# Transposing DMAs, three buffers deep, in place of TensorE's transposes of the normalized x

### Which function is being tuned?

```python
x = x + _layernorm(_L0_attn_ref(_layernorm(x), ...))   # this change acts in the first layer norm and in q, k, v
x = x + _layernorm(_L0_ffn_ref(_layernorm(x), ...))

def _L0_attn_ref(x, W_w, W_b, proj_w, proj_b, ln_g, ln_b, rpb):
    qkv = x @ W_w.T + W_b                        # x [2048, 1024] on a core; 16 heads of 64
    ...                                          # causal softmax with a relative bias, times v
    y = x + (o @ proj_w.T + proj_b)
    return layernorm(y) * ln_g + ln_b

def _weight_quant(w):                            # gate, up and down weights, 4096 x 1024 each
    scale = 1.0 / clip(mean(abs(w)), 1e-5)
    return clip(round(w * scale), -1, 1) / scale
def _L0_ffn_ref(x, w_gate, w_up, w_down):        # _bitlinear also quantizes its input rows to 8 bits
    return _bitlinear(silu(_bitlinear(x, w_gate)) * _bitlinear(x, w_up), w_down)
```

### Which lines change?

The eight TensorE transposes of a tile and ScalarE's eviction go. SyncE issues a transposing DMA from `xn_bf` straight into `xn_fm` instead, in its loop over x tiles: the transposition of tile t-4, then the load of tile t, then a weight block; the last four transpositions follow the loop. `xn_bf` has three buffers, and `norm_x` waits for the transposition three tiles back. The identity matrix and its load go.

```diff
-            ("xn_bf", [128, 2, D], ...)
+            ("xn_bf", [128, 3, D], ...)
+        def turned(E, t):
+            E.wait_ge(l_xtr[t % 3], 16 * (t // 3 + 1))
 # sync_program
+            def transpose_x(t):
+                E.wait_ge(v_xn, t + 1)
+                E.dma_start(out=xn_fm[:, :, t * 128:(t + 1) * 128], in_=xn_bf[:, t % 3, :], transpose=True
+                            ).then_inc(l_xtr[t % 3], 16)
             for t in range(4, NT):
-                E.wait_ge(v_xn, t - 3)
+                transpose_x(t - 4)
                 E.dma_start(out=x_sb[:, t % 4, :], in_=x_in[t * 128:(t + 1) * 128, :]).then_inc(l_x[t % 4], 16)
                 load_block(t - 4)
+            for t in range(NT - 4, NT):
+                transpose_x(t)
 # gpsimd_program
-            E.dma_start(out=id_bf[:], in_=id_in).then_inc(l_id, 16)
 # tensor_program
-            def transpose_x(t):
-                E.wait_ge(v_xn, t + 1)
-                ...
-                for c in range(8):
-                    mm = E.transpose(ps_tr[t % 2][:, c * 128:(c + 1) * 128], xn_bf[:, t % 2, c * 128:(c + 1) * 128], id_bf[:])
-                mm.then_inc(t_xtr, 1)
             def values(t):
-                E.wait_ge(a_xtr, t + 1)
+                turned(E, t)
             def small(n):
                 if a == 0:
-                    E.wait_ge(a_xtr, 4 * f + 4)
+                    for t in range(4 * f, 4 * f + 4):
+                        turned(E, t)
             for t in range(NT):
-                transpose_x(t)
 # vector_program
             def norm_x(t):
-                if t >= 2:
-                    E.wait_ge(t_xtr, t - 1)
+                if t >= 3:
+                    turned(E, t - 3)
 # scalar_program
-                E.wait_ge(t_xtr, t + 1)
-                E.activation(xn_fm[:, :, t * 128:(t + 1) * 128], ps_tr[t % 2][:].rearrange("p (a b) -> p a b", a=8),
-                             AF.Identity, scale=1.0).then_inc(a_xtr, 1)
```

More of the change, by code:

```diff
@@ L121, in build @@
     wdT = din("wdT", [INNER, D])
-    id_in = din("id_in", [128, 128])
     j_in = din("j_in", [128, 64])
@@ L139, in build @@
         v_own, a_own, p_own = sem("v_own"), sem("a_own"), sem("p_own")
-        l_const, l_id, l_j, v_set, l_bv, l_rpb = (sem("l_const"), sem("l_id"), sem("l_j"), sem("v_set"), sem("l_bv"),
+        l_const, l_j, v_set, l_bv, l_rpb = (sem("l_const"), sem("l_j"), sem("v_set"), sem("l_bv"),
                                                   sem("l_rpb"))
         l_x, v_mvx, p_rsx, v_xn = sems("l_x", 4), sem("v_mvx"), sem("p_rsx"), sem("v_xn")
-        t_xtr, a_xtr, l_wv, t_v, v_v = sem("t_xtr"), sem("a_xtr"), sem("l_wv"), sem("t_v"), sem("v_v")
+        l_xtr, l_wv, t_v, v_v = sems("l_xtr", 3), sem("l_wv"), sem("t_v"), sem("v_v")
         l_wqk, t_sm, a_sm = sems("l_wqk", 2), sem("t_sm"), sem("a_sm")
@@ L182, in build @@
         e0 = region(16512, [
-            ("id_bf", [128, 128], BF16, 2), ("j_bf", [128, 64], BF16, 2), ("ones_bf", [128, 64], BF16, 2),
+            ("j_bf", [128, 64], BF16, 2), ("ones_bf", [128, 64], BF16, 2),
             ("wrow", [128, 3, 128], F32, 4), ("wb_sb", [128, 24], F32, 4), ("wbq_sb", [128, 8], F32, 4),
@@ L201, in build @@
                          ("c1", [128, 2, D], BF16, 2), ("stage", [128, 4, D], F8, 1)])
-        region(e4, [("xn_bf", [128, 2, D], BF16, 2), ("bv_bc", [128, D], F32, 4)])
+        region(e4, [("xn_bf", [128, 3, D], BF16, 2), ("bv_bc", [128, D], F32, 4)])
         e6 = region(e5, [("mask_sb", [128, 128], F32, 4)])
@@ L211, in build @@
         region(offset["gu"], [("gu_i", [128, INNER], I32, 4)])
-        (id_bf, j_bf, ones_bf, wrow, wb_sb, wbq_sb, neghalf, mask_sb) = (place[n] for n in (
-            "id_bf", "j_bf", "ones_bf", "wrow", "wb_sb", "wbq_sb", "neghalf", "mask_sb"))
+        (j_bf, ones_bf, wrow, wb_sb, wbq_sb, neghalf, mask_sb) = (place[n] for n in (
+            "j_bf", "ones_bf", "wrow", "wb_sb", "wbq_sb", "neghalf", "mask_sb"))
         (mvx, rsx, nbx, st6, wacc, wsum, mw, th, nth) = (place[n] for n in (
@@ L231, in build @@
             ps_v = [psum(m, f"ps_v{i}", [128, D]) for i in range(2)]
-            ps_tr = [psum(m, f"ps_tr{i}", [128, D], BF16) for i in range(2)]
+            ps_unused = psum(m, "ps_unused", [128, D])
             ps_sm = [psum(m, f"ps_sm{i}", [128, 512]) for i in range(2)]
@@ L486, in tensor_program @@
         def tensor_program(E):
-            E.wait_ge(l_id, 16)
             E.wait_ge(v_set, 1)
-            def transpose_x(t):
-                E.wait_ge(v_xn, t + 1)
-                if t >= 2:
-                    E.wait_ge(a_xtr, t - 1)
-                for c in range(8):
-                    mm = E.transpose(ps_tr[t % 2][:, c * 128:(c + 1) * 128], xn_bf[:, t % 2, c * 128:(c + 1) * 128], id_bf[:])
-                mm.then_inc(t_xtr, 1)
             def values(t):
@@ L566, in weigh_values @@
                 if kt == 0:
-                    if quarter == 0:
-                        E.wait_ge(a_xtr, NT)
-                    else:
+                    if quarter:
                         E.wait_ge(a_ln, quarter)
@@ L661, in norm_x @@
                 E.wait_ge(p_rsx, t + 1)
-                if t >= 2:
-                    E.wait_ge(t_xtr, t - 1)
-                E.tensor_scalar(xn_bf[:, t % 2, :], x_sb[:, t % 4, :], mvx[:, t, 0:1], rsx[:, t:t + 1],
+                if t >= 3:
+                    turned(E, t - 3)
+                E.tensor_scalar(xn_bf[:, t % 3, :], x_sb[:, t % 4, :], mvx[:, t, 0:1], rsx[:, t:t + 1],
                                 OP.subtract, OP.mult).then_inc(v_xn, 1)
@@ L1046, in _host_inputs @@
         "wdT": np.ascontiguousarray(f(L0_ffn_w_down, dtype=np.float32).T),
-        "id_in": np.eye(128, dtype=np.float32),
         "j_in": np.concatenate([np.eye(64, dtype=np.float32)[::-1]] * 2, axis=0).copy(),
```

### What did one profiled run look like?

One profiled execution on the slowest core, in us unless ns is written; L12 is line 12 of the kernel. 1 busy time (PEld: TensorE's weight loads), 2 busy tenths in 40 slices (PEclk: granted clock), 3 DMA queues, 4 the chain that ended last, 5 costly groups with the idle time before them and its releaser, 6 DMA issues.

```text
span 1445.7 us, 24022 instructions; the slowest of 8 cores (1415.7 to 1445.7 us)
## 1 busy us (share of the span) xinstructions
PE 1241.0 (86%) x8064; PEld 499.7 (35%) x8064; DVE 816.6 (56%) x1137; ACT 588.1 (41%) x738; POOL 244.1 (17%) x385
## 2 busy tenths in 40 slices
PE   1889989998999998005799999999999999999984
PEld 0443323232233322002344444444444444444431
DVE  3674635354666688813566556665566556665531
ACT  1224868787688788001312332133222332133220
POOL 4230011010111211001102220222112220222002
PEclk9999999999999999557899999999999999999997
DMA  9659998898777888770155546555655647455554
GB/s 207 178 176 203 245 211 259 175 263 156 196 197 207 220 252 259 249 232 23 37 134 136 139 124 178 126 134 146 146 153 132 139 131 175 131 125 148 130 146 116
DMA packets 203687, 243.34 MB, mean 168 GB/s; under 512 B 92960, under 2 KB 167200, under 8 KB 203568
## 3 DMA queue, kind: packets, MB, share of 16 engines
q1 hardware_dynamic: 198624, 228.90, 60.0%
q0 software_dynamic: 4944, 12.90, 5.3%
HBM read 212.58 MB, written 16.91 MB: 159 GB/s over the span
## 4 chain that ended last, share of the span: by engine, by line
PE 40%; DMA 28%; DVE 16%; issue 7%; ACT 6%; POOL 1%; SPq 1%; DVEq 1%; POOLq 0%; ACTq 0%
PE ps_g L608 12%; PE ps_u L611 11%; PE ps_dn L623 11%; DMA chunk<-wuT 8%; DMA chunk<-wgT 8%; DMA chunk<-wdT 7%; DVE stage L713 3%; ACT gu_i L971 3%; DVE wacc L686 3%; PE ps_pj L596 2%; PE ps_v L506 2%; DMA x_sb<-x 2%; DVE wg_sb L713 1%; ACT g_act L965 1%; DMA b_bc<-lnb_row 1%
## 5 line engine op out<-in xcount | busy, mean ns | idle before, releaser
L928 ACT ACTIVATE p_sb<-ps_s 128x1024 bf16<-128x1024 f32 (+1 forms) x320 | 280.0, 900 | 62.6 <-PE ps_s L556 50.7
L608 PE MATMUL ps_g<-wg_sb,xq_fm 128*128 128x512 fp8e4 x1024 | 245.3, 383 | 32.2 <-DMA xq_fm<-xq_tm 30.4
L623 PE MATMUL ps_dn<-wd_sb,gq_fm 128*128 128x512 fp8e4 x1024 | 238.0, 381 | 15.1 <-ACT ob L977 12.4
L611 PE MATMUL ps_u<-wu_sb,xq_fm 128*128 128x512 fp8e4 x1024 | 243.7, 381 | 0.0
L808 DVE TENSOR_TENSOR gu<-g_act,ps_u 128x512 f32<-128x512 bf16 x128 | 87.5, 684 | 242.6 <-ACT g_act L965 242.6
L965 ACT ACTIVATE g_act<-ps_g,rsg 128x512 bf16<-128x512 f32 x128 | 87.0, 681 | 315.2 <-PE ps_u L611 315.2
L686 DVE TENSOR_REDUCE wacc<-chunk 128x1 f32<-128x1024 f32 x96 | 116.4, 1218 | 99.7 <-DMA chunk<-wdT 45.1
L608 PEld LDWEIGHTS ps_g<-wg_sb,xq_fm 128*128 128x128 bf16 x1024 | 100.5, 98 | 156.2 <-issue 38.7
L623 PEld LDWEIGHTS ps_dn<-wd_sb,gq_fm 128*128 128x128 bf16 x1024 | 100.3, 98 | 138.2 <-issue 19.6
L611 PEld LDWEIGHTS ps_u<-wu_sb,xq_fm 128*128 128x128 bf16 x1024 | 100.8, 98 | 122.7 <-issue 3.4
L551 PE MATMUL ps_s<-oT,k_sb 64*64 64x512 bf16 (+3 forms) x1280 | 122.9, 371 | 13.7 <-issue 8.1
(11 more groups left out here) (88 smaller groups left out, 1107.7 us busy)
## 6 DMA issues: line engine op xcount, KB each, us to landing
wd_sb<-wd_q SPq DMA_DIRECT2D x128, 512.0 KB, 3.9
chunk<-wgT SPq DMA_DIRECT2D x64, 512.0 KB, 5.9
chunk<-wuT SPq DMA_DIRECT2D x64, 512.0 KB, 6.0
chunk<-wdT SPq DMA_DIRECT2D x64, 512.0 KB, 5.3
x_sb<-x SPq DMA_DIRECT2D x16, 512.0 KB, 5.9
xr<-x SPq DMA_DIRECT2D x16, 512.0 KB, 4.6
out<-ob SPq DMA_DIRECT2D x16, 512.0 KB, 3.0
w<-rpb_bf POOLq DMA_DIRECT2D x16, 264.0 KB, 7.5
```

The lines of the kernel that those rows point to most:

```text
L608: E.matmul(ps_g[k % 2][:], xq_fm[:, t % 2, kc, :], wg_sb[:, kc, k * 512:(k + 1) * 512], start=(kc == 0), stop=(kc == 7))
L611: mm = E.matmul(ps_u[k % 2][:], xq_fm[:, t % 2, kc, :], wu_sb[:, kc, k * 512:(k + 1) * 512], start=(kc == 0), stop=(kc == 7))
L623: mm = E.matmul(ps_dn[:, fh * 512:(fh + 1) * 512], gq_fm[:, kc, :], wd_sb[:, pi % 4, kc - 4 * i, fh * 512:(fh + 1) * 512], start=(kc == 0) ...
L928: E.activation(p_sb[:, gg % 3, :, 0:n], ps_s[gg % 2][:, :, 0:n], AF.Exp, scale=1.0).then_inc(a_exp, 1)
```

### How long did it take before?

| | |
|---|---|
| time, median of 3 runs | 1458.52 us (1453.63 to 1458.85) |
| profiled execution, its own time | 1447.3 us |
| its span, slowest core (core 5) | 1445.7 us |
| TensorE matmul busy | 1241.0 us (86%) |
| VectorE busy | 816.6 us (56%) |
| ScalarE busy | 588.1 us (41%) |
| DMA, mean rate over the span | 168 GB/s |

### What happened to the run time?

Run time went up by 2.5%.

The kernel is slower. Against the kernel before, the ratio of times is 1.0252, with a 95% interval of 1.0182 to 1.0321, so about 37 us on 1456 us (median before, 4 runs). The runs that count took 1485.81 and 1491.12 us; the plain median of all four, 1521.53 us, contains two runs in which the cores of one die ran at a lower granted clock. The profiled execution took 1485.81 us, with a span of 1484.3 us on core 7, against 1445.7 us before: 38.6 us more.

A forecast was written before the change was run, and what follows sets the result against it. The weight stream was taken to set the end, passing on first-stage losses nearly one for one. Waits of 7 and about 14 us made 21, less about 4 and 2, so 15 us: 1474 us, range 1457 to 1494.

The forecast's parts named there:

- The end set by the weight stream: End of kernel: the weight stream's last store lands at 615 us, while TensorE is idle from 578 us.
- a loss in the first stage passes on one for one: First stage's last values, at 124.4 us: what is lost or gained there reaches the kernel's end nearly one for one.
- First q and k 7 us later: Start of first stage: q and k begin at about 46 us, not 38.7, needing tile 3's transposition from a full queue.
- TensorE waits 6 to 8 us at the second and third group of four tiles: First stage: TensorE waits for eviction, a weight unit and a transposing DMA, twice, about 14 us in all.
- loads of x that stand behind transpositions: SyncE's queue, first stage: the third ordering effect claimed, given no size of its own.
- 4 us back from the transposes taken off TensorE: First stage: sixteen transpositions leave TensorE, so about 4 us is taken from the 21 us of loss.
- 2 us of old waits: First stage: 2 us of waits that the old order had as well, taken from the 21 us of loss.
- The way to the other side: First stage ends about 4 us sooner, 1455 us, if transpositions overtake nothing; faster by over 0.5%: chance 0.10.

### Why was the prediction right in direction and short in size?

The forecast was slower, 1474 us, within 1457 to 1494. The measured ratio of 1.0252 is about 37 us, where the forecast's own sum was 15.

**The main cause.** Transpositions are held in SyncE's in-order queue behind weight-block loads that wait for a weight unit. With only those loads put two tiles later, the last values of the first stage end at 138.1 us instead of 165.1 (123.4 before the change; means of eight cores), and the time is 1.0088 of the kernel before instead of 1.0252: 27.0 of the 41.7 us of the stage, and about 24 of the 37 us of the time. The second cause is the DMAs themselves: when the same sixteen were added to the kernel before with nobody reading them, its stage grew by 14.6 us. The two do not simply add: later block loads alone also shorten the stage of the kernel before by 6.6 us, since loads of x stood behind the same waits, so a part of the 27.0 may be x and not the transpositions.

**The end set by the weight stream; a loss in the first stage passes on one for one.** Right. The stage ended 43.5 us later in the profiled core, the stream's last store 39.7 us later, and the span grew by 38.6 us. It held roughly in the five other kernels, whose ratios are known to 5 to 12 us: the stage and the time grew by 31.0 and 35 us with the transpositions issued from ScalarE, 14.7 and 13 with only the waiting blocks later, 14.6 and 17 with the unread DMAs, 11.8 and 7 with all blocks later, and fell by 6.6 and 6 with the blocks later in the kernel before.

**First q and k 7 us later, because tile 3's transposition stands in a full queue.** Right in direction, too small, and only in part by that mechanism: 12.3 us (38.71 to 50.98). The forecast counted what stands ahead of tile 3's transposition. The trace shows the first transpositions holding the issue of the loads of x behind them: 5.52 and 12.08 us for one transposition, 3.69 us for a load of x that took 0.33 us before. The load of x tile 4 went out at 17.23 instead of 11.51 us and landed at 38.8 instead of 28.1; VectorE reads it before it normalizes tile 3, which came at 40.45 instead of 29.73. Tile 3's transposition was then issued at 42.51, soon after the tile was ready, and took 8.2 us to land.

**TensorE waits 6 to 8 us at the second and third group of four tiles.** This is the mis-sized term: 13.86 and 16.17 us, 30.0 where the forecast had 14. The forecast had the transposition held only until values were evicted and one weight unit was done, 2.4 us. It named loads of x that stand behind transpositions, but gave them no price: VectorE, before that unit, needs the next tile's x, whose load stands in the same queue behind a transposition and an earlier wait of the same kind. Tile 7 was ready at 67.99 us and issued at 78.63, 10.6 us later; in that interval VectorE waited 3.26 us for x. A landing of 5.1 us followed, within the forecast's 3.4 to 6.

**Nothing was counted at the fourth group.** A wait of 8.90 us stood there. Tile 12's transposition was held for 19.6 us, until 131.29; tile 15 was normalized at 136.69 us, after VectorE had waited 1.35 us for that transposition to free its buffer, and q and k began at 147.60.

**4 us back from the transposes taken off TensorE, 2 us of old waits.** The first was not seen. TensorE's busy time over the stage is 78.00 us after and 78.21 before, with 95 matmuls fewer: in the waits the granted clock fell, 0.85 over the stage against 1.00, and three pairs of q and k took 17.4 us instead of 10.9. The forecast had no term for it. "TensorE: Matmul & The Clock Gate" of the Trainium skill, in the table of Part 1, gives 1.2 GHz as the idle state and 2.4 GHz as the busy one. The trace agrees: the granted clock was 0.50 from 76 to 84 us, in a wait, and 0.50 over the first 3 us of the pair behind it, and 1.00 over the values that followed. Not every wait cost it: with only the waiting blocks later, the pair behind a wait of 1.25 us took 3.61 us, and the one behind 4.69 us took 5.16. The old waits were worth more than 2 us: before, TensorE waited six times for a normalized tile, 8.1 us together, and after the change there are no such waits. So in the profiled cores the 43.5 us of the stage are 12.3 at the start and 38.9 of new waits, less 8.1 of old ones; 0.4 is left open.

**The way to the other side: TensorE runs ahead because DMAs land in 3.4 us.** It did not happen. They landed in 7.1 us in the median, 5.0 at best; TensorE's waits for each tile's normalization did go, but the waits for transpositions that came in their place were longer. Even at equal order, with the block loads two tiles later in both kernels, the stage with transposing DMAs ended 18.4 us later than with TensorE's transposes.

### What carries over to other kernels?

When a DMA that something waits for is put into an issuing engine's program, read every wait that stands ahead of it in that program, and follow each to its end: here a prefetch's buffer wait, worth 6.6 us while only loads stood behind it, closed a loop through VectorE and TensorE once transpositions did, and moving it gave 27 us back. Price such a DMA by its landing time in the stage where it will run, with that stage's queue, and not by the same DMA elsewhere (medians: 3.4 us in the feed-forward stage, 7.1 us here). Taking work off an engine gives nothing back if its place in the chain is filled by a longer wait, and a granted clock that falls in the wait is paid for afterwards: here 6.6 us over three pairs of q and k.

### What did the runs show of the hardware?

Issuing a DMA is not of fixed cost: a transposition took 1.22 us to issue on SyncE later in the stage and up to 13.63 us in the first 40 us of the kernel; a load of x went from 0.33 to 3.69 us there. ScalarE's queue was held in the same way, up to 11.16 us for one transposition. The share of busy DMA engines alone does not tell when: it was 1.03 from 20 to 40 us before the change, where a load of x was issued in 0.33 us, and 1.01 from 70 to 84 us after it, where a transposition took 1.22 us. The queue that issues the transpositions is the one that was held: with them on ScalarE, SyncE issued its loads of x in 0.33 us from the start. Nor does the share tell the bytes moved: from 20 to 40 us it was 1.03 to 1.06 over the eight cores with 226 to 250 GB/s before the change, and 1.04 to 1.12 with 183 to 205 GB/s after it. That it is the number of packets outstanding that holds the issue was not tried.

Sixteen transposing DMAs of 256 KB, read by nobody, lengthened the first stage by 14.6 us. "Advanced Engine Details and Errata" of the Trainium skill, section "X-Bar Transpose (TRN2)", calls such DMAs as fast as regular ones. The rows here do not bear that out for this stage: a transposition of 256 KB landed in 7.1 us in the median, a load of x of 512 KB beside it in 6.6. Leaving out the start, from 60 us on, the two medians are 5.3 and 5.5 us, so a transposition took as long as a load of twice its bytes. The two differ in source and in place in the queue as well, so this is no clean comparison.
